# Query and key stacks copied into place by DMAs, from fp32 transposes of four heads at a time

## The edit

The raw q and k (normalised, fp32, `qkraw`, now in two buffers) are transposed by TensorE four heads at a time: four transposes of 128x128 for a group, 16 for a batch in place of 64. ScalarE takes the hi part of the whole group out of PSUM into `group_T`, VectorE the lo part. SyncE then builds each head's stack with three DMAs from SBUF to SBUF, each 32 partitions by two runs of 1 KB, on the queue that carries the weights too. The transposes of group 0 are made in the batch before. The parts `oT` move out of the stacks into a buffer of their own, so four of the eight selector blocks are written once only. Several semaphores are merged.

```diff
-                def q_hi(b, ns): ...           # ScalarE: hi parts, 4 a batch
-                def ev_T(b, h): ...            # ScalarE: even heads out of PSUM
+                def T_hi(b, g):
+                    act.wait_ge(e_T, NG * b + g + 1)
+                    if b >= 1 or g >= 2:
+                        act.wait_ge(e_S, HEADS * b + HG * (g - 1))
+                    act.activation(by_feature(g, 0), b_t[0][:].rearrange("p (a n) -> p a n", a=2), ACT.Copy).then_inc(a_Thi, 1)
...
-                def q_lo(b, ns): ...           # VectorE: lo parts, 4 a batch
+                def T_lo(b, g):
+                    dve.wait_ge(a_Thi, NG * b + g + 1)
+                    dve.tensor_tensor(by_feature(g, 1), b_t[0][:].rearrange("p (a n) -> p a n", a=2),
+                                      by_feature(g, 0).bitcast(F32), ALU.subtract).then_inc(v_Tlo, 1)
...
-                        if s < HEADS and s % 2 == 1:
-                            dve.wait_ge(e_T, HEADS * b + s + 1)
-                            dve.tensor_copy(stacks[0:QW, s % 8, :], b_t[1][0:QW, :]).then_inc(v_evT, 1)
+                        if s % HG == 1 and s // HG + 1 < NG:
+                            T_lo(b, s // HG + 1)
...
+                def build_stack(b, h):                                  # SyncE
+                    g, j = h // HG, h % HG
+                    sp.wait_ge(v_Tlo, NG * b + g + 1)
+                    if h >= 8:
+                        sp.wait_ge(e_ST, HEADS * b + h - 8 + 1)
+                    elif b >= 1:
+                        sp.wait_ge(e_ST, HEADS * b)
+                        if h >= HG:
+                            sp.wait_ge(e_down, TB * b)
+                    pieces = group_T[j * DH:(j + 1) * DH, g % 2, :].rearrange("p (a n) -> p a n", a=4).bitcast(F32)
+                    for r, src in enumerate((pieces[:, 0:4:2, :], pieces[:, 1:3, :], pieces[:, 0:4:3, :])):
+                        sp.dma_start(stacks[r * DH:(r + 1) * DH, h % 8, :].rearrange("p (a n) -> p a n", a=2).bitcast(F32),
+                                     src).then_inc(d_stack[h % 8], 16)
...
+                for h in range(HG):
+                    build_stack(0, h)
                 for b in range(NB):
+                    for s in range(HEADS + LAG):
+                        if s == 1:
+                            for h in range(HG, 2 * HG):
+                                build_stack(b, h)
+                        if 2 * HG <= s + 2 < HEADS:
+                            build_stack(b, s + 2)
+                        if (b, s - 1) in half_at:
+                            u = half_at[b, s - 1]
+                            store_half(u)
+                            if u + 2 < NHALF:
+                                load_half(u + 2)
...
+                    if b + 1 < NB:
+                        for h in range(HG):
+                            build_stack(b + 1, h)
                     store_ght(b)
...
-                def stack_T(b, h):                                      # TensorE
-                    if h == 0:
-                        pe.wait_ge(v_qlo, 4 * (b + 1))
+                def qk_T(b, g):
+                    if g == 0:
+                        pe.wait_ge(v_qn, 4 * (b + 1))
...
-                    for half, src in ((0, q_tok), (1, k_tok)):
+                    for half in range(2):
                         for t in range(TB):
                             o = (half * TB + t) * P
-                            mm = pe.transpose(b_t[h % 2][0:QW, o:o + P].bitcast(F32R), src[:, t, h, :], ident_r[:])
+                            mm = pe.transpose(b_t[0][:, o:o + P], qkraw[:, b % 2, 2 * t + half, g * P:(g + 1) * P], ident[:])
                     mm.then_inc(e_T, 1)
 
                 def scores(b, h):
...
+                    pe.wait_ge(d_stack[h % 8], 48 * (2 * b + h // 8 + 1))
...
                 def max_T(b, g):
                     pe.wait_ge(v_max, HEADS * b + HG * (g + 1))
-                    pe.wait_ge(v_evT, 8 * b + min(2 * g + 3, HEADS // 2))
+                    if g == 0:
+                        pe.wait_ge(a_xaff, KC * min(b + 2, NB))
+                    else:
+                        pe.wait_ge(v_mrow, 2 * (NG * b + g))
...
+                qk_T(0, 0)
                 for b in range(NB):
                     for s in range(HEADS + LAG + 1):
-                        if s < HEADS:
-                            stack_T(b, s)
-                            if b + 1 < NB:
-                                qkv(b + 1, s // HG, s % HG)
+                        if s % HG == 0 and s // HG + 1 < NG:
+                            qk_T(b, s // HG + 1)
+                        if s < HEADS and b + 1 < NB:
+                            qkv(b + 1, s // HG, s % HG)
```

More of the change, by code:

```diff
@@ L189, in adaln_moe_program @@
             xt = [xt_or_ght[:, i * KC * SEQ:(i + 1) * KC * SEQ].rearrange("p (c s) -> p c s", c=KC) for i in range(2)]
-            qkraw = sb("qkraw", [P, 4, D])
+            qkraw = sb("qkraw", [P, 2, 4, D])
             sq = sb("sq", [P, 2, D])
-            q_tok = sb("q_tok", [P, TB, HEADS, QW], F32R)
-            k_tok = sb("k_tok", [P, TB, HEADS, QW], F32R)
+            group_T = sb("group_T", [P, 2, 4 * SEQ], F32R)
+            passage = sb("passage", [P, 4, 512], F32R)
             stacks = sb("stacks", [P, 8, 512], F32R)
@@ L228, in adaln_moe_program @@
             bias_out = sb("bias_out", [P, 2, D])
-            oT = stacks[:, 0:2, :], stacks[:, 2:4, :]
+            oT = passage[:, 0:2, :], passage[:, 2:4, :]
             yT = stacks[:, 4:6, :], stacks[:, 6:8, :]
@@ L236, in adaln_moe_program @@
             stage = tuple(t.rearrange("p a b -> p (a b)") for t in (
-                att[:], qkraw[:], resid[:, NT - 6:NT - 3, :], resid[:, NT - 3:NT, :],
+                att[:], qkraw[:, 1], resid[:, NT - 6:NT - 3, :], resid[:, NT - 3:NT, :],
                 att[:], resid[:, NT - 8:NT - 4, :], resid[:, NT - 4:NT - 1, :]))
@@ L242, in adaln_moe_program, with by_feature, stack_of @@
                          half_src[:].rearrange("p a b -> p (a b)"), bias_out[:].rearrange("p a b -> p (a b)"))
[L244 to L254, removed]
+            def by_feature(g, part):
+                return group_T[:, g % 2, :].rearrange("p (a l n) -> p a l n", a=2, l=2)[:, :, part, :]
+            def stack_of(h):
+                return stacks[0:QW, h % 8, :]
+            d_x = [sem(f"d_x{b}") for b in range(4)]
             d_cond, d_small, d_wemb = sem("d_cond"), sem("d_small"), [sem(f"d_wemb{c}") for c in range(KC)]
@@ L261, in adaln_moe_program @@
             a_ssx, a_table = sem("a_ssx"), Sem(sem("a_table"))
-            e_condT, e_ada, e_adaT = sem("e_condT"), sem("e_ada"), sem("e_adaT")
-            v_condT, v_ada, a_adarow, v_adarow = sem("v_condT"), sem("v_ada"), sem("a_adarow"), sem("v_adarow")
+            e_ada = sem("e_ada")
+            v_ada, a_adarow, v_adarow = sem("v_ada"), sem("a_adarow"), sem("v_adarow")
             a_sq = sem("a_sq")
@@ L267, in adaln_moe_program @@
             p_sq, p_gq, v_ss = sem("p_sq"), sem("p_gq"), sem("v_ss")
-            v_qn, a_qhi, v_qlo = sem("v_qn"), sem("a_qhi"), sem("v_qlo")
-            e_T, a_evT, v_evT = sem("e_T"), sem("a_evT"), sem("v_evT")
+            v_qn, e_T, a_Thi, v_Tlo = sem("v_qn"), sem("e_T"), sem("a_Thi"), sem("v_Tlo")
+            d_stack = [sem(f"d_stack{i}") for i in range(8)]
             e_S, v_max, e_mT, v_mrow, a_sel = sem("e_S"), sem("v_max"), sem("e_mT"), sem("v_mrow"), sem("a_sel")
@@ L324, in adaln_moe_program @@
             ROWS = 4
-            P_IDENT, P_ZEROS, P_CONSTS, P_VONES = 2, 3, 7, 9
+            P_IDENT, P_ZEROS, P_CONSTS, P_VONES, P_EYE = 2, 3, 7, 9, 9 + KC
+            E_CONDT, E_ADA, E_ADAT = 1, 1 + KC, 2 + KC
+            V_CONDT, V_AFFINE, V_GAINS = 1, 2, 3
             @block.sync
@@ L384, in store_ght @@
                     sp.dma_start(ght_dram[:, b, :, :], half_split[:].bitcast(F32)).then_inc(d_split, 16)
-                sp.wait_ge(e_ada, KC)
+                sp.wait_ge(e_ada, E_ADA)
                 sp.dma_start(bias_out[:, 0, :], a["up_b"].partition_broadcast(P)).then_inc(d_bias, 16)
@@ L396, in _ @@
                 sp.dma_start(slots_dram.rearrange("(e r) d -> e r d", r=REGION)[:, 0, :], gh_tok[0:E, 0, :]).then_inc(d_yzero, 16)
+                for h in range(HG):
+                    build_stack(0, h)
                 for b in range(NB):
[L398 to L412, removed]
+                    for s in range(HEADS + LAG):
[9 more added lines that the diff above has]
+                                load_half(u + 2)
+                        if b == 0 and s == HEADS:
+                            sp.wait_ge(v_wsplit.sem, NPART)
+                            for later in range(4, NB):
+                                load_x(later)
+                        if b == NB - 1 and s == HEADS - 2:
+                            sp.wait_ge(e_qkv, 6 * NB)
+                            sp.wait_ge(d_split, 16 * (NHALF + NB - 1))
+                            load_gh(sp, ght_early, 0)
```

(81 more changed lines are left out.)

9 lines of the change are left out of this document (4 added, 5 removed).

## The computation

```python
xn = rms_norm(x, g_norm) * (1 + scale) + shift       # scale, shift from cond
q, k, v = split_heads(xn @ W_qkv)                    # 16 heads of 32
q, k = rms_norm(q, g_q), rms_norm(k, g_k)
attn = softmax(einsum('bhqd,bhkd->bhqk', q, k) * 32 ** -0.5)
o = merge_heads(einsum('bhqk,bhkd->bhqd', attn, v))
y = o + o @ W_out
h = y @ down_w + down_b
gate, experts = top2(softmax(y @ router_w + router_b - cost))
out = sum_k gate[k] * expert[k](h) + 0.1 * shared_expert(h)
out = out @ up_w + up_b + gelu(y) @ core_w + core_b
return x + out
```

## Baseline

| | before |
|---|---|
| time, median of 3 | 833.49 us (831.76 to 835.06) |
| profiled execution: its time, its span | 831.15 us, 829.4 us |
| TensorE (PE) busy in the span | 757.2 us, 91% |
| VectorE (DVE) busy | 560.4 us, 68% |
| ScalarE (ACT) busy | 410.2 us, 49% |
| stretch 110 to 165 us: PE, DVE, ACT busy | 51.97, 43.75, 28.04 us of 55.00 |
| DMA share of that stretch | 0.30 |
| issue to landing, median: `out<-resid` 256 KB, `split_scratch<-half_split` 512 KB | 2.0 us, 2.9 us |

### One profiled run, no edit

The page is one execution under the profiler, slowest core; times in us unless marked ns, Lnnn a source line. Parts: engine busy times, 40 slices in busy tenths (PEclk is TensorE's granted clock), DMA queues, the critical chain, the costliest instruction groups (busy, mean ns, idle before and its releaser), DMA issues. The chain is left out here.

```text
span 829.4 us, 14894 instructions
## 1 busy us (share of the span) xinstructions
PE 757.2 (91%) x5353; PEld 675.5 (81%) x5353; DVE 560.4 (68%) x1325; ACT 410.2 (49%) x744; POOL 163.7 (20%) x172
## 2 busy tenths in 40 slices
PE   5969899998998999999999999888787999999998
PEld 1749788897887988888889888787687998999965
DVE  2978758866966876885886785664744454555686
ACT  3764664464465456457446556443443343444411
POOL 0222003023131221211302213002200111170340
PEclk9889999999999999999999999899999899999999
DMA  7960203403422332331340321801546687541143
GB/s 290 350 220 2 102 26 115 148 36 135 139 78 102 115 128 77 109 121 51 115 148 31 140 103 51 347 34 66 202 157 245 241 277 252 177 141 59 53 148 117
DMA packets 50669, 112.99 MB, mean 136 GB/s; under 512 B 5521, under 2 KB 25386, under 8 KB 47666
## 3 DMA queue, kind: packets, MB, share of 16 engines
q1 hardware_dynamic: 38802, 78.38, 26.8%
q0 software_dynamic: 6096, 28.32, 9.9%
q10 hardware_dynamic: 5712, 5.51, 2.0%
HBM read 62.37 MB, written 49.82 MB: 135 GB/s over the span
## 5 line engine op out<-in xcount | busy, mean ns | idle before, releaser
L997 PE MATMUL ps_pv<-v_rows,att 128*128 128x96 f32 x1024 | 134.0, 275 | 9.0 <-ACT att L552 7.5
L997 PEld LDWEIGHTS ps_pv<-v_rows,att 128*128 128x128 f32 x1024 | 125.6, 193 | 13.6 <-ACT att L552 8.8
L762 DVE TENSOR_REDUCE rowmax<-ps_s 128x2 f32<-128x512 f32 x128 | 87.8, 687 | 33.1 <-PE ps_s L952 32.8
L552 ACT ACTIVATE att<-ps_a 128x512 f32<-128x512 f32 x128 | 75.1, 592 | 51.4 <-PE ps_a L977 51.2
L885 PE MATMUL ps_mm<-early,xt_or_ght 128*128 128x512 f32 x172 | 79.3, 461 | 11.1 <-DVE xt_or_ght L691 7.4
L1401 DVE CAST hid_hi<-hid_f 128x256 fp32r<-128x256 f32 x118 | 35.5, 301 | 74.3 <-ACT hid_f L1329 73.3
L464 POOL TENSOR_TENSOR sq<-qkraw 128x512 f32<-128x512 f32 x28 | 29.3, 1045 | 275.8 <-ACT qkraw L523 275.8
L886 PE MATMUL ps_mm<-early,xt_or_ght 128*128 128x512 f32 x172 | 69.1, 402 | 0.0
L887 PE MATMUL ps_mm<-early,xt_or_ght 128*128 128x512 f32 x172 | 69.0, 401 | 0.0
L169 POOL DMA_INDIRECT slots_scratch<-gh_tok,slot_idx x32 | 39.3, 1228 | 147.9 <-DVE slot_idx L161 140.6
L977 PE MATMUL ps_a<-stacks 100*128 100x256 f32 x256 | 58.6, 311 | 1.7 <-DVE stacks L813 1.3
(11 more groups left out here) (365 smaller groups left out, 2007.3 us busy)
## 6 DMA issues: line engine op xcount, KB each, us to landing
split_scratch<-half_split SPq DMA_DIRECT2D x44, 512.0 KB, 2.9
half_src<-in_e_w SPq DMA_DIRECT2D x40, 256.0 KB, 3.3
ring_late<-split_scratch POOLq DMA_DIRECT2D x9, 1024.0 KB, 5.2
early<-split_scratch POOLq DMA_DIRECT2D x7, 1024.0 KB, 5.0
y_scratch<-gh_tok SPq DMA_DIRECT2D x1, 6400.0 KB
early<-split_scratch SPq DMA_DIRECT2D x6, 1024.0 KB, 12.4
gh_tok<-slots_scratch SPq DMA_DIRECT2D x21, 256.0 KB, 2.7
y_scratch<-y_slots ACTq DMA_DIRECT2D x21, 256.0 KB, 2.8
```

Of the source, the lines that this page charges most:

```text
L552: act.activation(att[:, h % 4, :], b_a[h % 2][:], ACT.Exp).then_inc(a_exp, 1)
L762: dve.tensor_reduce(rowmax[:, (h // HG) % 2, :, h % HG], b_s[h % 2][:].rearrange("p (t k) -> p t k", t=TB), AX.X, ALU.max).then_inc(v_max, 1)
L997: mm = pe.matmul(b_pv[:, o:o + PVW], att[:, h % 4, k * SEQ + t * P:k * SEQ + (t + 1) * P], v_rows[:, k, h * VW:h * VW + PVW], start=k == 0 ...
```

## On the chip

Run time went up by 4.9%.

The changed kernel takes 873.96 us (median of 4 runs, 872.3 to 881.9) against 834.27 us of the kernel before beside it: a ratio of 1.0486, 95% interval 1.0405 to 1.0567. It is slower by some 40 us.

The account below looks back on a forecast made before the run. It took TensorE's own work and the waits in front of it to bound the batches. Sum: 833.5 - 13 (transposes) - 7 (maxima's wait) + 6 (first batch) + 2 (stores before stacks), about 821 us, range 800 to 845 us.

Parts of the forecast that it names:

- Roughly 3.2 us against about three steps of slack: Stack DMAs: a head takes SyncE 1 us and lands some 2 us later, roughly 3.2 us, within about three steps.
- 2 us for stores in front of stacks: Heads 4 to 7 of each batch: stores of half a block ahead of some stacks cost perhaps 2 us in all.
- The price of an issue: SyncE's time to issue one of the 48 added DMAs a batch, taken as about 0.32 us.
- The other side of the bet: Stacks queue behind weight stores and SyncE's waits; half of 128 heads stall TensorE 0.5 us: +32 us, 853 us; slower 0.26.
- The saving on TensorE: Batches: removed transposes save 4.0 us, 16 added fp32 ones cost 2.4; 1.6 us a batch, 13 us over eight.
- TensorE is the bound: Batches: TensorE busy 51.97 of 55.00 us from 110 to 165 us, so its work and the waits before it count.
- The 7 us for the transpose of the maxima: TensorE's transpose of the maxima no longer waits for an odd head's copy; 7 of 8.6 us counted as saved.
- The first batch: Batch 0: SyncE sits in one issue until 49.5 us, so first stacks come near 54 instead of 48.5 us: +6 us.

## Afterwards

### Why the prediction was wrong

It forecast 821 us and the kernel took 873.96. The main cause is SyncE's issue time. A stack is the q and k parts of one head as the scores need them, now put together by three DMAs. Each of them occupies SyncE for 596 ns, 48 of them for 29 us of a batch, and the stores of the experts' weights stand behind them in the same program: they left 40.2 us late in all (1.2 us before). There is one buffer for a split half of the weights, so ScalarE, VectorE and TensorE waited in turn until its store had landed, TensorE for up to 9.5 us. Adding only such issues, with SyncE's waits in front of them, to the kernel before, with nobody waiting for the data, made its batches end (ScalarE's last copy of the experts' input) 33.6 us later and the kernel take 868.36 us; cutting them to a third at the same bytes, one DMA for each stack in place of three, brought the batches' end from 613.2 back to 575.1 us (573.7 before). Putting the stores between the builds of the stacks, at the same number of issues, brought back 27.1 of the 39.5 us. One experiment fits less well: with the weights' DMAs issued by GpSimd the stores left only 16.0 us late, yet the kernel took 870.04 us. There the stores took longer and VectorE waited 14.1 us for GpSimd; how much of the time each of these cost was not tried.

- **"Roughly 3.2 us against about three steps of slack"** is the step that failed: the forecast took the issues of one head and the landing (1 and 2.0 us, which make 3.0) and asked only who needs its stack. The stacks did come in time (6.4 us of waits in the whole run). It left out that four heads are issued in one go, 7.8 us, and that a store which has no stack to wait for queues behind them: the first store of each of batches 1 to 6 left 4.7 to 6.3 us late. The forecast allowed 2 us for stores in front of stacks; the harm came from stacks in front of stores, in the batches that have stores: 34.9 us in batches 1 to 6, 1.7 us in batch 7.
- **The price of an issue** was taken from a 512 KB store to HBM, 0.32 us. It was 0.60 us, and the same for 16, 64 and 192 KB. This term was mis-sized by a factor of two, 13 us of SyncE's time a batch. The trace of the kernel before held no DMA from SBUF to SBUF to take it from.
- **The other side of the bet** (half of the heads stall TensorE by 0.5 us, 853 us) named the queue but the wrong victim and too small a size: TensorE stalled in a few long waits, and after most of them its clock was at the 1.2 GHz level for some microseconds. Against the kernel with one DMA a stack, 26.4 us of the loss are idle time and 10.7 us are the same matmuls at a lower mean clock (0.94 against 0.97).
- **The saving on TensorE** (13 us) was sized well and still worth nothing. From the end of batch 0 to the end of batch 7 TensorE is busy 413.4 us with one DMA a stack, before 427.8: 14.4 us less work. But it is idle 42.4 us where it was idle 28.5, and the batches end no earlier. Reading 52 of 55 us busy as "TensorE is the bound" was too narrow: splitting the weights at later, closer steps in the kernel before, with all its TensorE work untouched, made its batches end 16.7 us later.
- **The 7 us for the transpose of the maxima**, which no longer waits for a copy, did not come either. Its 8.6 us of waits fell to 0.6, but the next matmuls, the transposed scores, then waited for VectorE's negated maxima: 1.7 us in all before, 13.8 us with one DMA a stack and the weights' splitting moved to later steps. VectorE's new lo part stands where its copy stood. The forecast counted nothing for VectorE because it was off the path; here it is on it. That another order on VectorE would give the 7 us back was not tried.
- **The first batch** was forecast to lose 6 us behind the zeroing of the scratch; it lost 2.9.

3.5 us of the loss lie behind the batches (259.2 us there against 255.7); their cause was not sought.

### What to carry to other kernels

Before work moves to DMAs, count the issues and price them by a row of the same kind, here from SBUF to SBUF; where the trace has none, measure one first. Then ask what else that issuing engine must do between them: in this kernel a burst of twelve issues delayed the store behind it by some 5 us, though the store needed none of their data. A single buffer that is filled by two engines and emptied by a store ties those engines to the store's issue; look for it before calling the busiest engine the bound. A wait that a change removes may only move to the next instruction; ask what that one waits for. When a change is slow, compare the same milestone batch by batch: here the batches without weight stores lost next to nothing, which names the pair that collides.

### What the runs showed of the hardware

SyncE's time for a DMA did not follow its size: 0.59 to 0.60 us from SBUF to SBUF in two runs a partition (16 KB in runs of 256 bytes, 64 KB and 192 KB in runs of 1 KB), 0.32 us for the 512 KB store to HBM with one run a partition. Two runs a partition do not explain it alone: the load `gh_tok<-slots_scratch`, 256 KB from HBM in two pieces of 1 KB for each of 128 partitions, took SyncE 0.38 us (median of 20). Whether it is SBUF on both sides was not tried. Right behind a burst of stack DMAs the same 512 KB store took 0.58 us (at 280.34 us in batch 3; 0.32 us at 284.99). A 512 KB store issued from GpSimd landed in 3.3 us, from SyncE in 3.0.
